# Count matrices of a graph kernel made and stored in one orientation, and read through transposing DMAs by the third sum

## The chip, the cores and the metric

The kernel runs on one core of one Trainium2 chip, as one launch. The metric is the device time of the launch in microseconds (us), median of several runs. Engines: PE is TensorE, which multiplies; DVE is VectorE; ACT is ScalarE; POOL is GpSimd; SP is SyncE, which here only issues DMAs.

## The reference, cut to what matters

Four graph layers over 3125 nodes and 53,125 directed edges, each with a residual. Two kinds of sums over edges come from one product: how many edges run from node s to node d.

```
def _sage(x, src, dst, Wn, bn, Wr):                     # layer 0, called twice
    agg = segment_sum(x[src], dst, num_segments=N)      # into dst
    ...
propagated = segment_sum(features[col] * w[:, None], row, num_segments=num_nodes)   # layer 2: into row = src
```

The first and second sum (both calls of `_sage`) run into dst, the third (layer 2) into src. Layers 1 and 3 are attention layers and are not touched.

## The kernel before, in words

Nodes lie in 25 tiles of 128. A **count matrix** is 128 x 128: how many edges lead from each node of one src tile to each node of one dst tile. It is the product of two one-hot matrices over up to 128 edges (`hot`, made on DVE: one for the src lanes, one for the dst lanes). A sum into dst is then, for each count matrix, three matmuls with it as the stationary operand (the rows of the features come in three bf16 parts), 128 x 64 each, added into `acc` in PSUM. A sum into src needs the same matrices with rows and columns exchanged. Matmul takes the stationary operand transposed, so "into dst" wants src on the partitions and "into src" wants dst there.

Eight count matrices make an **octet**. There are 131: 79 "first" octets (one matrix for each of the 625 pairs of tiles; the columns of `acc` are fixed numbers, matmuls on L1051) and 52 "later" ones (the edges beyond 128 of a pair; the columns are read from a table, `TENSOR_LOAD` on L1040, matmuls on L1047). The two kinds are mixed evenly, about first, first, later, first, later. An octet is made in two **quads** of four matrices, 261 quads in all (the last first octet holds one matrix).

Three stages use them, each between two barriers of all engines:

- **sort_dst** (`sort_and_multiply`) makes the matrices, adds the first sum, and stores the matrices in DRAM. For each quad DVE writes `hot` (L1172, two buffers), PE multiplies it twice (`multiply`, L1132): once for the dst orientation into the PSUM bank `made_dst`, once for src into `made_src`, one bank each. ACT copies both to SBUF (L1117, `held_dst` and `held_src`, three buffers each), and SP stores both (L1092) in `blocks_into_dst` and `blocks_into_src`. After the first quad of octet o, PE adds octet o-1 (`add`), which waits until ACT has copied its second quad.
- **sort_src** (`sort_and_sum`) loads `blocks_into_dst` again and adds the second sum.
- **gcn_sum** (`sum_blocks`) loads `blocks_into_src` octet by octet (`HeldBlocks`, four buffers; SP issues the load of octet o+4 when PE is done with octet o) and adds the third sum.

In sort_dst the edge records are also sorted by dst (class `Placing`). 52 groups of 1024 edges are spread over the octets by `spots`: a **slot**, every two or three octets. In a slot DVE works out the positions of one group and the one-hot matrices of the next (`dve_pick`, `dve_base`, `dve_hots`; L541 to L580, the last and longest being `same`, L550), and PE looks up the places (`pe_look`, 24 matmuls, L528 to L530) and counts what came before in the next group (`pe_before`, prefix products, 36 matmuls, L515 and L518). `pe_before` of group g+1 waits for `same` of group g+1. POOL then scatters the group's records, one indirect DMA (L686) for each of 8 x 52 = 416 chunks, behind a small gate instruction (L1183) that waits for the group's places (`dst_edges_slot`, L580).

Each engine runs its own instructions in the order written; waits on counting semaphores link them. The order on PE and DVE is that of the Python loops over octets.

## Time and profile before

| | us |
|---|---|
| median of 3 runs | 4261.19 (4260.78 to 4265.11) |
| the profiled execution, its own time | 4263.2 |
| its span | 4261.2 |
| PE, DVE, ACT, POOL busy | 2874.1, 2373.3, 812.3, 2186.0 |
| sort_dst, from 722.8 to 1519.6 | 796.8 |
| gcn_sum, from 3145.1 to 3439.5 | 294.4 |

Stages follow one another, so a stage's time is part of the whole. A row of a view names the engine, the line, the operation, and the tile that is written, with the tile that is read behind the arrow; buffer numbers are left out. "Idle before, releaser" is the time that an engine stood still before such instructions, and what ended it. PEclk is the granted clock of TensorE as a share of 2.4 GHz.

### The profile page before, as it was taken

To read this page: it belongs to the slowest core of one execution; us is meant where nothing else is said; L and a number is where in the kernel's file an instruction comes from. 1 tells how busy PE (TensorE), PEld (TensorE's weight loads), DVE (VectorE), ACT (ScalarE), POOL (GpSimd) and SP (SyncE) were. 2 spreads that over 40 slices of the span, in tenths; PEclk is the share of its full clock that TensorE was granted. 3 is DMA by queue.
4 is the path that set the end of the run, shared out by engine and by line. 5 is a ranking of instruction groups with operands and counts; after the bars stand their busy time and mean duration, and the time that the engine had idled before them with its cause. 6 is when DMAs were issued, how large, how long until landed. Compare 5 with 4: busy or idle time off the path is not lost. (4 is left out here: it accounts for less than half of the span.)

```text
span 4261.2 us, 97154 instructions
## 1 busy us (share of the span) xinstructions
PE 2874.1 (67%) x33372; PEld 2394.9 (56%) x33373; DVE 2373.3 (56%) x5708; ACT 812.3 (19%) x2097; POOL 2186.0 (51%) x2408
## 2 busy tenths in 40 slices
PE   4666664777777749999951466666459964666663
PEld 3545552666666638888841355555447753555553
DVE  7777776666666635555523466666420025666664
ACT  1222221333333321112110111111100011111111
POOL 1777771555555616767640377777000005777770
PEclk6555555666666665555555555555555555555555
DMA  2422211444444415655676244444024403333340
GB/s 69 138 75 70 67 52 47 141 141 141 141 141 140 137 56 156 167 162 164 171 75 17 71 100 100 100 100 96 5 60 121 119 25 92 96 98 95 98 90 9
DMA packets 452992, 419.99 MB, mean 99 GB/s; under 512 B 267719, under 2 KB 313420, under 8 KB 452704
## 3 DMA queue, kind: packets, MB, share of 16 engines
q1 hardware_dynamic: 374922, 339.92, 30.0%
q0 software_dynamic: 68096, 66.33, 7.5%
q10 hardware_dynamic: 9686, 9.60, 0.7%
q8 instruction: 217, 3.56, 0.4%
q14 instruction: 71, 0.58, 0.0%
HBM read 309.26 MB, written 106.34 MB: 98 GB/s over the span
## 5 line engine op out<-in xcount | busy, mean ns | idle before, releaser
L1575 POOL DMA_INDIRECT attend_pass_rows<-mix_values,attend_pass_rec x440 | 445.8, 1013 | 142.8 <-issue 140.8
L1575 POOL DMA_INDIRECT attend_pass_rows<-keys_values,attend_pass_rec x440 | 446.4, 1015 | 130.7 <-issue 125.6
L686 POOL DMA_INDIRECT by_dst<-dst_edges_rec,dst_edges_slot x416 | 429.6, 1033 | 140.1 <-issue 139.2
L686 POOL DMA_INDIRECT by_src<-src_edges_rec,src_edges_slot x416 | 403.7, 970 | 137.1 <-issue 136.5
L686 POOL DMA_INDIRECT by_pair<-pair_edges_rec,pair_edges_slot x416 | 400.7, 963 | 133.1 <-issue 133.1
L1566 POOL MEMSET attend_pass_gate<- 128x2 f32 x2 | 0.2, 99 | 731.7 <-POOLq L111 731.7
L1590 PE MATMUL attend_pass_bank<-attend_queries,attend_pass_turned 128*128 x2640 | 348.7, 234 | 7.4 <-issue 5.2
L1590 PEld LDWEIGHTS attend_pass_bank<-attend_queries,attend_pass_turned 128*128 128x128 bf16 x2640 | 274.5, 104 | 70.3 <-issue 9.5
L1596 PE MATMUL attend_pass_bank<-all_ident,attend_pass_logits 128*32 128x128 f32 (+1 forms) x110 | 42.5, 387 | 381.7 <-DVE attend_pass_logits L1838 201.2
L1172 DVE TENSOR_TENSOR sort_dst_hot<-all_firsts,all_lane_quads 128x1024 bf16<-128x1024 bf16 x157 | 109.0, 695 | 286.8 <-PE sort_dst_made_src L1132 286.8
L1117 ACT CAST sort_dst_held_dst<-sort_dst_made_dst 128x512 bf16<-128x512 f32 x261 | 152.7, 585 | 504.6 <-PE sort_dst_made_dst L1132 504.6
L1596 PEld LDWEIGHTS attend_pass_bank<-all_ident,attend_pass_logits 128*32 128x32 f32 (+1 forms) x110 | 10.5, 96 | 396.3 <-issue 186.4
L1047 PE MATMUL sage_acc<-all_parts,sort_dst_held_dst 128*128 x1248 | 174.0, 226 | 74.3 <-issue 73.2
L1609 PE MATMUL attend_acc<-attend_pass_sent,attend_pass_inner 128*128 128x68 bf16 (+1 forms) x2640 | 167.2, 246 | 71.0 <-DVE attend_pass_sent L1659 71.0
L1609 PEld LDWEIGHTS attend_acc<-attend_pass_sent,attend_pass_inner 128*128 128x128 bf16 x2640 | 149.6, 132 | 102.5 <-issue 102.4
L1047 PEld LDWEIGHTS sage_acc<-all_parts,sort_dst_held_dst 128*128 128x128 bf16 x1248 | 127.9, 102 | 128.5 <-issue 90.8
L1047 PE MATMUL gcn_acc<-all_parts,gcn_sum_held 128*128 x1248 | 173.9, 225 | 19.6 <-issue 18.2
L1132 PE MATMUL sort_dst_made_dst<-sort_dst_hot 128*128 128x128 bf16 x1041 | 165.3, 294 | 23.9 <-ACT sort_dst_held_dst L1117 23.7
L1617 PE MATMUL attend_pass_runs_bank<-attend_pass_ends,attend_pass_sent 128*68 128x2 bf16 (+1 forms) x2640 | 171.4, 197 | 0.0
L550 DVE SCALAR_TENSOR_TENSOR sort_pairs_same<-sort_pairs_key_rows,sort_pairs_keys,sort_pairs_fixed 128x128 bf16<-128x128 f32 x416 | 112.1, 342 | 103.9 <-ACT sort_pairs_keys L499 103.9
L1132 PE MATMUL sort_dst_made_src<-sort_dst_hot 128*128 128x128 bf16 x1041 | 169.2, 297 | 0.1
L1423 DVE TENSOR_TENSOR all_wide<-gcn_acc,all_scale 128x1600 f32<-128x1600 f32 x1 | 1.8, 1824 | 296.2 <-PEq L111 296.2
(641 smaller groups left out, 7270.2 us busy)
## 6 DMA issues: line engine op xcount, KB each, us to landing
blocks_into_dst<-sort_dst_held_dst SPq DMA_DIRECT2D x130, 256.0 KB, 2.1
blocks_into_src<-sort_dst_held_src SPq DMA_DIRECT2D x130, 256.0 KB
sort_src_held<-blocks_into_dst SPq DMA_DIRECT2D x130, 256.0 KB
gcn_sum_held<-blocks_into_src SPq DMA_DIRECT2D x130, 256.0 KB, 2.8
sort_pairs_key_rows<-pair_edges_key_rows SPq DMA_DIRECT2D x52, 512.0 KB
sort_dst_key_rows<-dst_edges_key_rows SPq DMA_DIRECT2D x52, 512.0 KB
sort_src_key_rows<-src_edges_key_rows SPq DMA_DIRECT2D x52, 512.0 KB
edge_terms<-sort_src_terms SPq DMA_DIRECT2D x110, 128.0 KB
```

The source lines that it names most:

```text
L550: last = nc.vector.scalar_tensor_tensor(self.same[b][:, u, :], self.key_rows[b][:, u * P:(u + 1) * P], self.keys[b][:, u:u + 1], self.earlier,
L686: nc.gpsimd.indirect_dma_start(out=out, out_offset=bass.IndirectOffsetOnAxis(ap=e.place[:, c:c + 1], axis=0), in_=e.rec[:, c, :], in_offse ...
L1047: last = nc.tensor.matmul(sums[:, bass.ds(to[j], D)], block[:, j, :], parts[:, part, :, :].rearrange("p t f -> p (t f)")[:, bass.ds(frm[j] ...
L1117: nc.scalar.copy(held[c][b][:, low:high, :], made_ps[c][:, 0:high - low, :]).then_inc(kept[c], 1)
L1132: last = nc.tensor.matmul(made_ps[c][:, j, :], hot[i % 2][:, 1 - c, :, j], hot[i % 2][:, c, :, j], start=True, stop=True)
L1172: nc.vector.tensor_tensor(hot[i % 2][:], places[:, :, t:t + QUAD].unsqueeze(2).to_broadcast([P, 2, P, QUAD]), k.lane_quads[:].unsqueeze(1) ...
L1423: nc.vector.tensor_tensor(out, sums, scale[:].unsqueeze(2).to_broadcast([P, NT, D]), ALU.mult).then_inc(scaled, 1)
L1575: nc.gpsimd.indirect_dma_start(out=w.rows[b][:, u, :], out_offset=None, in_=table, in_offset=bass.IndirectOffsetOnAxis(ap=rec[b][:, u, 0:1 ...
L1590: last = nc.tensor.matmul(front.asked(u), turned[b][:, u, :], queries[:, j, bass.ds(to[u], front.asks)], start=(j == 0), stop=(j == 2))
L1596: nc.tensor.transpose(logits_ps, w.logits[:], k.ident[:]).then_inc(logits_turned, 1)
L1609: last = nc.tensor.matmul(flat(acc[:])[:, bass.ds(to[u], W)], inner[b][:, u, :], sent[b][:, j, u, :], start=False, stop=True, skip_group_c ...
L1617: last = nc.tensor.matmul(runs_ps[:, u, :], sent[b][:, j, u, :], ends[b][:, u, :], start=(j == 0), stop=(j == 2))
```

## The change

Count matrices are made in one orientation only. `multiply` has one product per matrix, written in turn to two PSUM banks (`made_ps[i % 2]`), and waits for ACT's copy of the quad before last. ACT copies and SP stores one set, `blocks`. `hot` has four buffers, so that DVE waits for the product of four quads back. `pe_before` moves from the slot's octet to the following octet, ahead of its first `multiply`. gcn_sum reads `blocks` with a transposing DMA (`dma_start_transpose`) in place of a plain load; sort_src reads the same `blocks` plainly, as before.

```diff
--- before.py
+++ after.py
@@ -1058,27 +1058,26 @@
+    HOTS, HELD = 4, 3
     with ExitStack() as ctx:
         at = Stage(nc, ctx, name)
         gate = at.sb("gate", [P, 2])
         before_bank, look_bank = at.ps("before_ps", [P, BANK]), at.ps("look_ps", [P, BANK])
         fixed = before_bank[:, BANK - 2 * P - 32:BANK]
         placing = Placing(at, nc, k, e, r, before_bank, look_bank, fixed, False)
-        hot = at.sb2("hot", [P, 2, P, QUAD], BF16)
-        held = [[at.sb(f"held_{n}{b}", [P, U, P], BF16) for b in range(3)] for n in ("src", "dst")]
-        made_ps = [at.ps(f"made_{n}", [P, QUAD, P]) for n in ("src", "dst")]
+        hot = [at.sb(f"hot{b}", [P, 2, P, QUAD], BF16) for b in range(HOTS)]
+        held = [at.sb(f"held{b}", [P, U, P], BF16) for b in range(HELD)]
+        made_ps = at.ps2("made", [P, QUAD, P])
         moved = [at.gather_sem(f"moved{b}") for b in range(2)]
         gated, fixed_in = at.sem("gated"), at.sem("fixed_in")
-        hots, summed = at.sem("hots"), at.sem("summed")
-        made, kept = at.sem2("made"), at.sem2("kept")
-        stored = [at.sem(f"stored{c}{b}") for c in range(2) for b in range(3)]
+        hots, made, kept, summed = at.sem("hots"), at.sem("made"), at.sem("kept"), at.sem("summed")
+        stored = [at.sem(f"stored{b}") for b in range(HELD)]
         block = at.block()
         slots = spots(G)
-        by_end = [table.rearrange("(o p) w -> o p w", p=P) for table in blocks]
-        each_end = (DST, SRC)
+        by_octet = blocks.rearrange("(o p) w -> o p w", p=P)
         def stores_of(b, o):
-            return 16 * len(range(b, o, 3))
+            return 16 * len(range(b, o, HELD))
         @block.sync
         def _(sp):
@@ -1086,13 +1085,11 @@
             for o in range(OCTETS):
                 if o in slots and slots[o] < G - 2:
                     placing.sp(sp, slots[o], slots[o] % 2)
-                n = octet(o)[2]
-                for c in each_end:
-                    sp.wait_ge(kept[c], quads_before(o + 1))
-                    sp.dma_start(by_end[c][o][:, 0:n * P], flat(held[c][o % 3][:, 0:n, :])).then_inc(stored[3 * c + o % 3], 16)
-            for c in range(2):
-                for b in range(3):
-                    sp.wait_ge(stored[3 * c + b], stores_of(b, OCTETS))
+                n, b = octet(o)[2], o % HELD
+                sp.wait_ge(kept, quads_before(o + 1))
+                sp.dma_start(by_octet[o][:, 0:n * P], flat(held[b][:, 0:n, :])).then_inc(stored[b], 16)
+            for b in range(HELD):
+                sp.wait_ge(stored[b], stores_of(b, OCTETS))
             for b in range(2):
                 sp.wait_ge(moved[b], 16 * U * (G // 2))
@@ -1105,16 +1102,14 @@
             for o in range(OCTETS):
                 if o in slots and slots[o] + 2 < G:
                     placing.act(act, slots[o] + 2, slots[o] % 2)
-                n, b = octet(o)[2], o % 3
-                if o >= 3:
-                    act.wait_ge(summed, o - 2)
-                    for c in range(2):
-                        act.wait_ge(stored[3 * c + b], stores_of(b, o))
+                n, b = octet(o)[2], o % HELD
+                if o >= HELD:
+                    act.wait_ge(summed, o - HELD + 1)
+                    act.wait_ge(stored[b], stores_of(b, o))
                 for low in range(0, n, QUAD):
                     i, high = quads_before(o) + low // QUAD, min(n, low + QUAD)
-                    for c in each_end:
-                        act.wait_ge(made[c], i + 1)
-                        nc.scalar.copy(held[c][b][:, low:high, :], made_ps[c][:, 0:high - low, :]).then_inc(kept[c], 1)
+                    act.wait_ge(made, i + 1)
+                    nc.scalar.copy(held[b][:, low:high, :], made_ps[i % 2][:, 0:high - low, :]).then_inc(kept, 1)
         @block.tensor
         def _(pe):
@@ -1125,23 +1120,22 @@
             def multiply(i, n):
                 pe.wait_ge(hots, i + 1)
-                for c in each_end:
-                    if i > 0:
-                        pe.wait_ge(kept[c], i)
-                    for j in range(n):
-                        last = nc.tensor.matmul(made_ps[c][:, j, :], hot[i % 2][:, 1 - c, :, j], hot[i % 2][:, c, :, j], start=True, stop=True)
-                    last.then_inc(made[c], 1)
+                if i > 1:
+                    pe.wait_ge(kept, i - 1)
+                for j in range(n):
+                    last = nc.tensor.matmul(made_ps[i % 2][:, j, :], hot[i % HOTS][:, SRC, :, j], hot[i % HOTS][:, DST, :, j], start=True, stop=True)
+                last.then_inc(made, 1)
             def add(o):
-                pe.wait_ge(kept[DST], quads_before(o + 1))
-                add_octet(nc, pairs, parts, acc, held[DST][o % 3], o, DST).then_inc(summed, 1)
+                pe.wait_ge(kept, quads_before(o + 1))
+                add_octet(nc, pairs, parts, acc, held[o % HELD], o, DST).then_inc(summed, 1)
             for o in range(OCTETS):
                 if o in slots:
-                    g = slots[o]
-                    placing.pe_look(pe, g, g % 2)
-                    if g + 1 < G:
-                        placing.pe_before(pe, g + 1, (g + 1) % 2)
+                    placing.pe_look(pe, slots[o], slots[o] % 2)
+                if o - 1 in slots and slots[o - 1] + 1 < G:
+
+                    placing.pe_before(pe, slots[o - 1] + 1, (slots[o - 1] + 1) % 2)
                 n = octet(o)[2]
                 multiply(quads_before(o), min(n, QUAD))
                 if o > 0:
@@ -1167,9 +1161,9 @@
                 places = pairs.laters if octet(o)[0] else pairs.firsts
                 for low in range(0, n, QUAD):
                     i, t = quads_before(o) + low // QUAD, octet(o)[1] + low
-                    if i > 1:
-                        dve.wait_ge(made[SRC], i - 1)
-                    nc.vector.tensor_tensor(hot[i % 2][:], places[:, :, t:t + QUAD].unsqueeze(2).to_broadcast([P, 2, P, QUAD]),
+                    if i >= HOTS:
+                        dve.wait_ge(made, i - HOTS + 1)
+                    nc.vector.tensor_tensor(hot[i % HOTS][:], places[:, :, t:t + QUAD].unsqueeze(2).to_broadcast([P, 2, P, QUAD]),
                                             k.lane_quads[:].unsqueeze(1).to_broadcast([P, 2, P, QUAD]), ALU.is_equal).then_inc(hots, 1)
             placing.dve_pick(dve, G - 1, (G - 1) % 2)
@@ -1190,14 +1184,18 @@
     COPIES = 4
-    def __init__(self, at, nc, blocks):
+    def __init__(self, at, nc, blocks, turned=False):
+        self.turned = turned
         self.nc, self.blocks = nc, blocks.rearrange("(o p) w -> o p w", p=P)
         self.held = [at.sb(f"held{b}", [P, U, P], BF16) for b in range(self.COPIES)]
         self.loaded, self.used = [at.sem(f"held_loaded{b}") for b in range(self.COPIES)], at.sem("held_used")
     def sp_load(self, sp, o):
         n, b = octet(o)[2], o % self.COPIES
-        sp.dma_start(flat(self.held[b][:, 0:n, :]), self.blocks[o][:, 0:n * P]).then_inc(self.loaded[b], 16)
+        if self.turned:
+            sp.dma_start_transpose(self.held[b][:, 0:n, :], self.blocks[o][:, 0:n * P]).then_inc(self.loaded[b], 16)
+        else:
+            sp.dma_start(flat(self.held[b][:, 0:n, :]), self.blocks[o][:, 0:n * P]).then_inc(self.loaded[b], 16)
     def sp_start(self, sp):
         for o in range(self.COPIES):
@@ -1311,7 +1309,7 @@
     with ExitStack() as ctx:
         at = Stage(nc, ctx, name)
-        held = HeldBlocks(at, nc, blocks)
+        held = HeldBlocks(at, nc, blocks, turned=True)
         block = at.block()
         @block.sync
@@ -2241,7 +2239,7 @@
         buckets.count, buckets.place, buckets.first = (sb(f"bucket_{n}", [P, NT]) for n in ("count", "place", "first"))
         pairs.firsts, pairs.laters, pairs.offsets = sb("firsts", [P, 2, FIRSTS], BF16), sb("laters", [P, 2, CH], BF16), sb("pair_offsets", [1, 2, CH], I32)
         edge_terms = dram("edge_terms", (P * CA, D))
-        blocks = [dram(f"blocks_into_{n}", (OCTETS * P, U * P), BF16) for n in ("src", "dst")]
+        blocks = dram("blocks", (OCTETS * P, U * P), BF16)
         parts = sb("parts", [P, 3, NT, D], BF16)
         thirds = [parts[:, j, :, :] for j in range(3)]
         summed, own = wide[:, :, 0:D], wide[:, :, D:P]
@@ -2341,7 +2339,7 @@
             node_stage(nc, "own0", k, own0)
             with ExitStack() as sums:
                 acc = sums_of(sums, "sage2")
-                sort_and_sum(nc, "sort_src", k, e_src, outof, by_src, filled[1], 16 * 20, pairs, parts, acc, blocks[DST], DST, EdgeTerms(nc, k, c.mix, by_dst, edge_terms))
+                sort_and_sum(nc, "sort_src", k, e_src, outof, by_src, filled[1], 16 * 20, pairs, parts, acc, blocks, DST, EdgeTerms(nc, k, c.mix, by_dst, edge_terms))
                 scale_sums(nc, "sage2_mean", acc, scale, summed)
         for r, n in zip(rows, ("dst", "src")):
             r.link, r.node, r.ends, r.inner = sb(f"link_{n}", [P, CA + 1]), sb(f"node_{n}", [P, 4]), sb(f"ends_{n}", [P, CA, 2]), sb(f"inner_{n}", [P, CA])
@@ -2394,7 +2392,7 @@
         node_stage(nc, "start2", k, start2, roots=2)
         with ExitStack() as sums:
             acc = sums_of(sums, "gcn")
-            sum_blocks(nc, "gcn_sum", k, pairs, parts, acc, blocks[SRC], SRC)
+            sum_blocks(nc, "gcn_sum", k, pairs, parts, acc, blocks, SRC)
             scale_sums(nc, "gcn_scale", acc, scale, summed)
         linear(nc, "gcn", k, wide, c.gcn, D, c.gcn_bias, tall)
```

How PE's order moves, around the second slot of sort_dst (g = 1 at octet 2). First the kernel before, from the second quad of octet 1 on; the 24 rows of `pe_look` are cut to three:

```order
L1132 MATMUL sort_dst_made_src<-sort_dst_hot 128x128 x4
L528 MATMUL sort_dst_look_ps<-sort_dst_base_high,sort_dst_turned 128x25
L529 MATMUL sort_dst_look_ps<-sort_dst_base_rest,sort_dst_turned 128x25
L530 MATMUL sort_dst_look_ps<-all_ones,sort_dst_same 128x25
...
L515 MATMUL sort_dst_before_ps<-sort_dst_tiles,sort_dst_lanes 128x25 x28
L518 MATMUL sort_dst_before_ps<-sort_dst_tiles,sort_dst_lanes 128x25 x8
L1132 MATMUL sort_dst_made_dst<-sort_dst_hot 128x128 x4
L1132 MATMUL sort_dst_made_src<-sort_dst_hot 128x128 x4
L1051 MATMUL sage_acc<-all_parts,sort_dst_held_dst 128x64 x24
```

Then the changed kernel at the same place, one octet further to where the prefix products now stand:

```order
L528 MATMUL sort_dst_look_ps<-sort_dst_base_high,sort_dst_turned 128x25
L529 MATMUL sort_dst_look_ps<-sort_dst_base_rest,sort_dst_turned 128x25
L530 MATMUL sort_dst_look_ps<-all_ones,sort_dst_same 128x25
...
L1126 MATMUL sort_dst_made<-sort_dst_hot 128x128 x4
L1051 MATMUL sage_acc<-all_parts,sort_dst_held 128x64 x24
L1126 MATMUL sort_dst_made<-sort_dst_hot 128x128 x4
L515 MATMUL sort_dst_before_ps<-sort_dst_tiles,sort_dst_lanes 128x25 x28
L518 MATMUL sort_dst_before_ps<-sort_dst_tiles,sort_dst_lanes 128x25 x8
L1126 MATMUL sort_dst_made<-sort_dst_hot 128x128 x4
L1040 TENSOR_LOAD all_pair_offsets x2
```

The src product is gone from each quad, and the prefix products stand behind one add and two products more than before.

On SP, all of gcn_sum between two branches of the program, first the kernel before, then the changed one:

```order
L1317 UNCONDITIONAL_BRANCH
L1200 DMA gcn_sum_held<-blocks_into_src 128x1024 x129
L1200 DMA gcn_sum_held<-blocks_into_src 128x128
L1200 DMA gcn_sum_held<-blocks_into_src 128x1024
L1312 UNCONDITIONAL_BRANCH
```

```order
L1315 UNCONDITIONAL_BRANCH
L1196 DMA_TRANSPOSE gcn_sum_held<-blocks 128x8x128 x129
L1196 DMA_TRANSPOSE gcn_sum_held<-blocks 128x1x128
L1196 DMA_TRANSPOSE gcn_sum_held<-blocks 128x8x128
L1310 UNCONDITIONAL_BRANCH
```

The count and the places of the loads stay; each turns eight blocks of 128 x 128 on its way.

## Rows read from the trace of the kernel before

**Rows 1.** Busy time by stretch: sort_dst, sort_src, gcn_sum (us busy, instructions in brackets).

```profile
core 0: us, PE busy (x) PEld busy (x) DVE busy (x) ACT busy (x) POOL busy (x), PEclk, DMA share, GB/s
722.80:1519.60 796.80, 617.47 (x8325) 535.14 (x8325) 484.70 (x1342) 284.57 (x572) 439.47 (x468) 0.65 0.43 138
1587.00:2200.00 613.00, 577.65 (x7237) 494.56 (x7235) 332.16 (x1092) 115.05 (x383) 414.82 (x468) 0.53 0.58 161
3145.10:3439.50 294.40, 273.98 (x3127) 224.47 (x3127) 0.00 (x0) 0.00 (x0) 0.00 (x0) 0.58 0.42 118
```

**Rows 2.** The products on PE in sort_dst: busy us, mean ns | idle before.

```profile
L1132 PE MATMUL sort_dst_made_src<-sort_dst_hot 128*128 128x128 bf16 x1041 | 169.2, 297 | 0.1
L1132 PE MATMUL sort_dst_made_dst<-sort_dst_hot 128*128 128x128 bf16 x1041 | 165.3, 294 | 23.9 <-ACT sort_dst_held_dst L1117 23.7
```

**Rows 3.** Waits in sort_dst, all engines: us in total, times, longest us.

```profile
DVE sort_dst_hot L1172 <- PE sort_dst_made_src L1132: 288.0, 157, 5.5
POOL sort_dst_gate L1183 <- DVE dst_edges_slot L580: 225.9, 48, 20.7
...
PE sort_dst_before_ps L515 <- DVE sort_dst_same L550: 82.6, 28, 5.4
PE sage_acc L1047 <- issue: 73.2, 52, 2.3
...
PE sort_dst_made_dst L1132 <- ACT sort_dst_held_dst L1117: 23.7, 80, 0.3
...
DVE sort_dst_base L559 <- PE sort_dst_before_ps L518: 1.3, 1, 1.3
```

**Rows 4.** Timeline of PE over two octets: start us, us, engine, line.

```profile
1122.11 0.65 PE L1132 MATMUL sort_dst_made_src<-sort_dst_hot 128*128 128x128 bf16 x4
1122.58 1.46 PE L1051 MATMUL sage_acc<-all_parts,sort_dst_held_dst 128*128 128x64 bf16 x24
1123.85 0.64 PE L1132 MATMUL sort_dst_made_dst<-sort_dst_hot 128*128 128x128 bf16 x4
1124.31 0.65 PE L1132 MATMUL sort_dst_made_src<-sort_dst_hot 128*128 128x128 bf16 x4
1125.25 0.63 PE L1132 MATMUL sort_dst_made_dst<-sort_dst_hot 128*128 128x128 bf16 x4 [0.30 <-ACT sort_dst_held_dst L1117]
1125.70 0.65 PE L1132 MATMUL sort_dst_made_src<-sort_dst_hot 128*128 128x128 bf16 x4
1127.94 3.30 PE L1047 MATMUL sage_acc<-all_parts,sort_dst_held_dst 128*128 x24 [1.59 <-issue]
1131.23 0.63 PE L1132 MATMUL sort_dst_made_dst<-sort_dst_hot 128*128 128x128 bf16 x4
```

**Rows 5.** The issuing of scatters on POOL, first gate and last scatter.

```profile
734.73 0.21 POOL L1183 TENSOR_TENSOR sort_dst_gate<-sort_dst_gate 128x1 f32<-128x1 f32 x1 [20.66 <-DVE dst_edges_slot L580]
...
1518.63 0.95 POOL L686 DMA_INDIRECT by_dst<-dst_edges_rec,dst_edges_slot  x1 [0.31 <-issue]
```

**Rows 6.** gcn_sum: times of its loads to landing; then SP's waits.

```profile
DMA to landing us min/median/max: 1.8/2.8/4.6
...
SPq L1200 <- PE gcn_acc L1047: 167.6, 50, 4.1
SPq L1200 <- PE gcn_acc L1051: 71.8, 77, 2.3
```

**Rows 7.** DMA from 2200 to 2262 us (mark_dst): busy tenths in 40 slices, packets.

```profile
DMA  0000099999999999999999999900000000000000
...
DMA packets 56385, 0.23 MB, mean 4 GB/s; under 512 B 56384, under 2 KB 56384, under 8 KB 56384
```

**Rows 8.** DMA in sort_dst, by queue.

```profile
q1 hardware_dynamic: 52022, 107.35, 40.5%
q0 software_dynamic: 13280, 0.88, 1.8%
```

## Prediction

> **What bounds the kernel now.** I read the page for the stages, then for each of the two stages that change the busy time by stretch, the waits by engine, and a piece of the timeline. Stages stand one behind another, so what is saved in one is saved in all. sort_dst takes 796.8 us, gcn_sum 294.4 [rows 1].
>
> In gcn_sum nothing but PE computes: it is busy 274.0 of 294.4 us [rows 1], one octet in 294.4 / 131 = 2.25 us. SP waits 167.6 + 71.8 = 239 us for PE to free a buffer, and a load lands in 2.8 us (4.6 at most) [rows 6]. So PE is the bound and the loads have room.
>
> In sort_dst no engine is full: PE 617, DVE 485, POOL 439 of 797 us [rows 1]. What counts is who waits for whom. DVE waits 288.0 us for PE to free a `hot` buffer, POOL 225.9 us for the places that DVE works out, so both stand behind PE [rows 3]. PE itself waits 82.6 us for `same` ahead of the prefix products, 73.2 us at the 52 later octets (the table load), and 23.7 us for ACT's copy [rows 3]. PE and its waits set the stage.
>
> **The change part by part, sort_dst.**
>
> *One product in place of two.* In the timeline a quad's product holds PE for 0.46 to 0.47 us (1122.11 to 1122.58, 1123.85 to 1124.31) [rows 4]; the means of 297 ns are pipelined spans [rows 2] and would count double. From the product of one quad to the next that needs ACT's copy it takes 1.40 us (1123.85 to 1125.25), of which PE waits 0.30 [rows 4]. Now from the second quad of octet o-1 to the add of o-1. Before: 1.40 + 2 x 0.465 = 2.33 us. After: two products, 0.93 us, and then the add waits until the copy is there, again 1.40 us after the quad's start. Saved: 0.93 us at each of 79 first octets, 73 us. The 23.7 us for ACT are not saved apart; they come back as 0.47 us ahead of the add, and that is in the 1.40.
>
> *Later octets.* The table load can be issued once the src product is off (1125.70) and the first matmul comes 2.24 us later (1127.94) [rows 4]. Before: 1.85 + 2.24 = 4.09 us from the second quad. After, the load stands behind the wait for the copy: 1.40 + 2.24 = 3.64. Saved 0.45 us, and 0.46 + 0.23 = 0.69 where a slot lies between; 0.5 on the mean, 52 times: 26 us.
>
> *Two banks.* They take the wait for the last copy off the product, which is in these sums. ACT has 285 of 797 us of work [rows 1] and loses half of its copies.
>
> *Later prefix products, four `hot` buffers.* `pe_before` of the next group stands one octet later, and DVE can be four quads ahead, so `same` is done when PE comes to it. Of the 82.6 us, 5.4 are at the start of the stage (the longest) [rows 3] and stay: 77 us saved. The 36 matmuls remain, but they now stand between the second quad and the next first one, where PE would wait 0.47 us for the copy: 51 x 0.47 = 24 us more. The move makes a new wait: `dve_base` needs the later prefix products, and behind it on DVE stand the one-hot matrices of the next group and the quads' `hot`, and POOL behind the places. With slots two octets apart DVE may wait there, 1 to 2 us in half of the slots; PE has up to four quads in hand meanwhile, 2 x 1.4 us and an add, which covers it.
>
> *Sum for PE:* 73 + 26 + 77 + 24 = 200 us.
>
> *What is late next.* POOL runs from 734.73 to 1519.58, 784.9 us, and waits in it for places 225.9 - 20.7 = 205.2 us [rows 3, 5]. The rest, 579.7 us or 11.15 us for each group's eight scatters and its gate, stays. So POOL cannot give more than 205 us. DVE has 797 - 288 = 509 us with its small waits and is not the bound. PE and POOL come out 5 us apart, so a hiccup of either shows, and the last group's scatters start only behind the last pick. For both I give back 7 us, an estimate between nothing and one group's 11.15. sort_dst: 193 us saved.
>
> *Stores.* SP issues 131 stores less, about 34 MB of the 107 MB on its queue at a DMA share of 40.5% [rows 8]. Nobody waits for them: 0.
>
> **gcn_sum.** No row shows a transposing DMA; its price is bounded. Lower end: that of the plain load, which takes 42% of the engines in 294.4 us [rows 1], 0.94 us an octet. If the source is read in rows of 256 bytes, an octet is 1024 packets, 64 for each of 16 engines. The queue of sort_dst gives 0.405 x 795 x 16 / 52,022 = 99 ns for packets of 2 KB, the scatters 0.018 x 795 x 16 / 13,280 = 17 ns for 66 bytes [rows 8]; between them 25 ns for 256 bytes, 1.6 us an octet. Upper ends: mark_dst fetches single words, 56,384 packets in 21 slices of 1.55 us, 32.6 us, or 9.2 ns for each packet of an engine [rows 7]. Written in pieces of 32 bytes an octet is 512 for each engine, 4.7 us; written in single elements, 8192, 75 us. I take 1.6 us, since the instruction is made for whole blocks and its rows are long. That is below 2.25 us an octet, and with four buffers a load has the time of about three octets, 6.8 us, to land, against 2.8 plus 0.7. So it is hidden but for the first: +2 us.
>
> The Trainium skill speaks on both sides. "DMA: Bandwidth & Descriptors", section "Latency and other measured facts", gives 261 GB/s for a transposing DMA whose middle dimension isn't contiguous: 1.0 us for 256 KB, hidden too. "VectorE: DVE Perf Modes", section "The three transpose paths", gives 1309 ns for one block of 128 x 128 by DMA; eight in a row would be 10.5 us an octet, gcn_sum 1372 us, and the kernel about 5146 us. No run here shows either yet; it would be the third rival below at a higher price.
>
> **Total.** 4263.2 - 193 + 2 = 4072 us for an execution like the profiled one, whose own time lies 2.0 us above the median of the runs. Forecast: 4070 us. Its own range is 4050 (nothing given back, POOL less disturbed) to 4100.
>
> **The rivals.**
>
> 1. *The engines wait in turn* (13%). The new wait of DVE for the later prefix products costs what the move saves: the 77 us stay and only 123 are gained, so 4140. For it: DVE has 509 us of its own, POOL 580, PE about 597, in a stage of 604. Against it: DVE waits only 1.3 us in the whole stage for prefix products now [rows 3], and there are four buffers.
> 2. *Transposes follow one another* (13%). If one starts only when the last has landed, an octet costs the 2.8 us to landing [rows 6], gcn_sum 131 x 2.8 = 367 us, +73: 4070 + 71 = 4141. For it: one queue, and a unit that turns. Against it: a plain load may still be under way when the next is issued (2.8 us to landing at a pace of 2.25), and nothing in the program asks for less here.
> 3. *Slower than before* (11%): the transpose moves in small pieces. At 4.7 us an octet gcn_sum is 131 x 4.7 = 616 us, +321: 4389. It decides from (294 + 191) / 131 = 3.7 us an octet on. For it: turning 2-byte elements scatters what was one row over 128 partitions, and the strided fetch of mark_dst moves 0.23 MB in 32.6 us, 7 GB/s [rows 7], where gcn_sum has 118 [rows 1]. Against it: 3.7 us an octet is already four times the plain load's 0.94.
>
> **How the numbers follow.** Forecast 63%, the rivals 13, 13 and 11%. The range of 8 in 10 takes in the forecast and the two rivals around 4140: 4045 to 4165. A measurement of this kernel tells 0.2% (8.5 us) from no change. Faster by more: 88%, that is the forecast, both milder rivals and a sliver less. Within 0.2%: 2%, where the transpose costs just the gain. Slower: 10%.
>
> **What the profile would show.** Products of 1041 matmuls once, not twice; PE's wait for `same` near 5 us; DVE's wait for `hot` below 50 us; POOL's wait for places near 20 us after the first; the stage sort_dst near 604 us; gcn_sum 294 to 300 us with PE hardly waiting for a DMA, and a landing of 3 to 4 us. Wrong it would be through a landing above 6 us, an issue of one transpose that holds SP's queue longer than 2.25 us, or a DVE that waits over 100 us at `dve_base`.

## The result, and the profile after

| | before | after |
|---|---|---|
| median, us | 4260.98 (4258.93 to 4265.11) | 4102.88 (4097.84 to 4109.89) |
| ratio | | 0.9629 (95%: 0.9612 to 0.9646) |
| sort_dst, us | 796.8 | 642.9 |
| gcn_sum, us | 294.4 | 297.0 |

The changed kernel is 158.1 us faster. That is inside the range of 4045 to 4165, 33 us above the forecast of 4070, and 3 us above the 4050 to 4100 that the forecast gave for itself. Line numbers have moved: L1126 is the product, L1112 ACT's copy, L1166 `hot`, L1177 the gate, L1196 the load of gcn_sum. The stages by stretch, against [rows 1], gcn_sum both times from its first load to the end of its last matmul:

```profile
core 0: us, PE busy (x) PEld busy (x) DVE busy (x) ACT busy (x) POOL busy (x), PEclk, DMA share, GB/s
720.60:1363.50 642.90, 480.53 (x7284) 413.96 (x7284) 481.80 (x1342) 156.42 (x311) 504.17 (x468) 0.65 0.39 118
2988.70:3285.70 297.00, 272.93 (x3127) 223.69 (x3127) 0.00 (x0) 0.00 (x0) 0.00 (x0) 0.57 0.63 117
```

POOL is busy 504 us in sort_dst, where it was 439, though it has the same 468 instructions. The waits of that stage (engine, line and what it waited for: sum in us, times, longest), against [rows 3]:

```profile
ACT sort_dst_held L1112 <- PE sort_dst_made L1126: 415.7, 232, 7.5
POOL by_dst L686 <- issue: 123.8, 406, 4.6
PE sage_acc L1047 <- issue: 61.7, 52, 2.4
DVE sort_dst_base L559 <- PE sort_dst_before_ps L518: 35.5, 25, 1.9
PE sort_dst_made L1126 <- DVE sort_dst_hot L1166: 26.8, 22, 3.6
DVE sort_dst_same L550 <- DMA sort_dst_key_rows<-dst_edges_key_rows: 22.1, 24, 2.3
POOL sort_dst_gate L1177 <- DVE dst_edges_slot L580: 18.7, 1, 18.7
DVE sort_dst_hot L1166 <- PE sort_dst_made L1126: 13.3, 28, 2.7
```

DVE's 288 us for a free `hot` have become 13.3. POOL's gate waits once, at the start, where it waited 48 times. From then on POOL always finds its places ready, and nobody waits for POOL but the end of the stage: GpSimd looks like the bound now, which half_scatters tests below. The groups on POOL (busy us, mean ns of one):

```profile
L686 POOL DMA_INDIRECT by_dst<-dst_edges_rec,dst_edges_slot x416 | 476.8, 1146 | 126.9 <-issue 123.8 <-DVE dst_edges_slot L580 3.1
L1177 POOL TENSOR_TENSOR sort_dst_gate<-sort_dst_gate 128x1 f32<-128x1 f32 x52 | 27.4, 527 | 19.8 <-DVE dst_edges_slot L580 18.7
```

The same group before the change, on the page of that kernel:

```profile
L686 POOL DMA_INDIRECT by_dst<-dst_edges_rec,dst_edges_slot x416 | 429.6, 1033 | 140.1 <-issue 139.2
```

A scatter takes 1146 ns where it took 1033, 47 us in all. The mean hides two kinds. A piece of the timeline of the changed kernel, DVE first (start, length, engine, line; xN are N in a row):

```profile
910.52 1.28 DVE L1166 TENSOR_TENSOR sort_dst_hot<-all_laters,all_lane_quads 128x1024 bf16<-128x1024 bf16 x2
911.73 2.63 DVE L1166 TENSOR_TENSOR sort_dst_hot<-all_firsts,all_lane_quads 128x1024 bf16<-128x1024 bf16 x4
914.28 0.36 DVE L571 TENSOR_TENSOR sort_dst_picked<-sort_dst_look_ps,sort_dst_tiles 128x200 f32<-128x200 f32 x1
...
920.45 1.28 DVE L1166 TENSOR_TENSOR sort_dst_hot<-all_laters,all_lane_quads 128x1024 bf16<-128x1024 bf16 x2
921.66 0.68 DVE L1166 TENSOR_TENSOR sort_dst_hot<-all_firsts,all_lane_quads 128x1024 bf16<-128x1024 bf16 x1
```

And POOL in the same stretch:

```profile
910.41 0.96 POOL L686 DMA_INDIRECT by_dst<-dst_edges_rec,dst_edges_slot  x1 [4.58 <-issue]
911.68 2.77 POOL L686 DMA_INDIRECT by_dst<-dst_edges_rec,dst_edges_slot  x1 [0.30 <-issue]
914.76 0.96 POOL L686 DMA_INDIRECT by_dst<-dst_edges_rec,dst_edges_slot  x1 [0.30 <-issue]
...
920.80 1.58 POOL L1177 TENSOR_TENSOR sort_dst_gate<-sort_dst_gate 128x1 f32<-128x1 f32 x1
```

Six one-hot instructions (L1166) run without a gap from 910.52 to 914.36. The scatter issued at 911.68 ends at 914.45, just behind the last of them, after 2.77 us; its neighbours take 0.96. The gate at 920.80, 0.2 us of work, ends at 922.38 behind the run that ends at 922.34. Over the stage 42 scatters take more than 1.8 us, the longest 3.85; before the change one did, 2.09. One-hot instructions come in longer runs now because DVE has four `hot` buffers to fill when a slot is over, and PE frees some while it fills them: 23 runs have six instructions, where before the change the longest, 52 of them, had two.

What counts is where a scatter begins. All 49 scatters above 1.3 us begin inside such a run, and they end 0.07 to 0.14 or 0.83 to 0.86 us behind its end. The 48 that begin ahead of a run and are overtaken by it take 0.96 us in the mean, as the one at 910.41 does. Time above 0.96 us adds up to 78 us over the 416 scatters, where it was 31: that is the difference of 47.

In gcn_sum, against [rows 6] (queue, issue durations in ns min/median/max, landing in us min/median/max):

```profile
L1196 SPq DMA_TRANSPOSE gcn_sum_held<-blocks x131: 1129/1307/2694, 2988.7 to 3276.1; - x131
...
DMA to landing us min/median/max: 2.2/3.6/5.5
```

```profile
q1 hardware_dynamic: 137440, 34.13, 61.7%
```

The second block gives packets, MB and share of 16 engines in 2988.7 to 3289.0. SP still waits 79.1 + 71.3 us for PE to free a buffer, so the loads keep their room; it was 239 us. The stage is 2.6 us longer, and most of that lies at its start: PE waits longer ahead of the first octet and of the first later one. The changed kernel:

```profile
2992.74 2.97 PE L1051 MATMUL gcn_acc<-all_parts,gcn_sum_held 128*128 128x64 bf16 x48 [2.10 <-DMA gcn_sum_held<-blocks]
2998.09 3.36 PE L1047 MATMUL gcn_acc<-all_parts,gcn_sum_held 128*128 x24 [2.39 <-issue]
```

The kernel before:

```profile
3147.76 2.74 PE L1051 MATMUL gcn_acc<-all_parts,gcn_sum_held 128*128 128x64 bf16 x48 [0.70 <-DMA gcn_sum_held<-blocks_into_src]
3151.54 3.38 PE L1047 MATMUL gcn_acc<-all_parts,gcn_sum_held 128*128 x24 [1.04 <-issue]
```

### The profile page after: what moved, and what is told of

It is laid out like the page before. It is cut to its first block and busy times, and to the rows that moved or that the text cites. A ratio compares the mean times of both kernels' runs of the same rounds, so it can differ in the third digit from the quotient of the medians.

```text
span 4108.1 us, 94544 instructions
## 1 busy us (share of the span) xinstructions
PE 2734.8 (67%) x32331; PEld 2269.1 (55%) x32332; DVE 2370.4 (58%) x5708; ACT 683.9 (17%) x1836; POOL 2255.8 (55%) x2408
## 5 line engine op out<-in xcount | busy, mean ns | idle before, releaser
L686 POOL DMA_INDIRECT by_dst<-dst_edges_rec,dst_edges_slot x416 | 476.8, 1146 | 126.9 <-issue 123.8
L1112 ACT CAST sort_dst_held<-sort_dst_made 128x512 bf16<-128x512 f32 x261 | 151.5, 585 | 415.7 <-PE sort_dst_made L1126 415.7
L1047 PE MATMUL sage_acc<-all_parts,sort_dst_held 128*128 x1248 | 173.8, 220 | 63.0 <-issue 61.7
L1047 PEld LDWEIGHTS sage_acc<-all_parts,sort_dst_held 128*128 128x128 bf16 x1248 | 125.8, 101 | 119.1 <-issue 79.5
L1047 PE MATMUL gcn_acc<-all_parts,gcn_sum_held 128*128 x1248 | 174.0, 225 | 21.8 <-issue 20.5
L1126 PE MATMUL sort_dst_made<-sort_dst_hot 128*128 128x128 bf16 x1041 | 160.5, 294 | 26.9 <-DVE sort_dst_hot L1166 26.8
L1047 PEld LDWEIGHTS gcn_acc<-all_parts,gcn_sum_held 128*128 128x128 bf16 x1248 | 127.9, 102 | 69.3 <-issue 31.7
L1615 PEld LDWEIGHTS attend_pass_runs_bank<-attend_pass_ends,attend_pass_sent 128*68 128x68 bf16 (+1 forms) x2640 | 162.1, 165 | 5.5
```

The costliest lines, as they stand in the source:

```text
L686: nc.gpsimd.indirect_dma_start(out=out, out_offset=bass.IndirectOffsetOnAxis(ap=e.place[:, c:c + 1], axis=0), in_=e.rec[:, c, :], in_offse ...
L1047: last = nc.tensor.matmul(sums[:, bass.ds(to[j], D)], block[:, j, :], parts[:, part, :, :].rearrange("p t f -> p (t f)")[:, bass.ds(frm[j] ...
L1112: nc.scalar.copy(held[b][:, low:high, :], made_ps[i % 2][:, 0:high - low, :]).then_inc(kept, 1)
L1126: last = nc.tensor.matmul(made_ps[i % 2][:, j, :], hot[i % HOTS][:, SRC, :, j], hot[i % HOTS][:, DST, :, j], start=True, stop=True)
L1615: last = nc.tensor.matmul(runs_ps[:, u, :], sent[b][:, j, u, :], ends[b][:, u, :], start=(j == 0), stop=(j == 2))
```

## The experiments

**Theory A.** sort_dst is bound by GpSimd, and GpSimd is slower than in the profile before because DVE's one-hot instructions, both inputs in SBUF, hold up its scatters while they run, the longer in a row the worse. **Rivals.** B: PE or DVE bounds the stage (the new wait at `dve_base`, 35.5 us), and the scatters only stretch into the time. C: of the three edits in the stage one does the work and the others cost. For gcn_sum: the 2.6 us are the price of transposing, or something else. Experiments are edits of the changed kernel; each is compared with the kernel before on the same chip, and the experiments of different chips by that ratio. Stage times, waits and durations come from one profiled execution of each kernel. "Stage" is from the first prefix product to the end of the last scatter of sort_dst, 642.2 us in the changed kernel.

**half_scatters**: is POOL the bound? Half of the scatters are left out, so later stages work on an incomplete list, and only sort_dst is read.

```diff
-                scatter_group(nc, e, out, g, moved)
+                scatter_half(nc, e, out, g, moved)     # 4 of a group's 8 chunks, in sort_dst alone
```

> The changed kernel with only the first four of each group's eight scatters into the dst-sorted list left in (208 of 416 left out, so later stages read default records there). Theory A: GpSimd is the bound of sort_dst, so the stage falls from 643 us to what TensorE and VectorE need, 580 to 605 us. Theory B (TensorE or VectorE is the bound): it stays at 640.

Measured: ratio 0.9499 (0.9485 to 0.9514), 4048.07 us; stage 574.2 us. POOL waits for places again, 52 times:

```profile
POOL sort_dst_gate L1183 <- DVE dst_edges_slot L580: 291.5, 52, 18.7
```

So with POOL unloaded PE and DVE need 574 us, 6 less than the lower end expected, and in the changed kernel POOL sets the other 68. B falls.

**hots_apart**: what makes POOL slow? DVE gives each quad's one-hot instruction singly between parts of a slot's placing work (behind the pick, behind `base`, before `turned`, in the middle of `same`), in place of all behind it. The work is the same, DVE's order alone changes.

```diff
+                        hot_quad()                     # behind dve_pick
...
-                        placing.dve_hots(dve, g + 1, (g + 1) % 2, (g + 1) // 2)
-                for low in range(0, n, QUAD): ...      # this octet's quads
+                            hot_quad()
+                            placing.dve_hots_apart(dve, g + 1, (g + 1) % 2, (g + 1) // 2, hot_quad)
+                while given[0] < quads_before(o + 1):
+                    hot_quad()
```

> The changed kernel with another order on VectorE alone: the one-hot matrices of the quads (L1166) stand singly between the parts of the placing work, not four to six in a row. Theory A (sort_dst now lasts as long as GpSimd's scatters, and these are stretched by runs of one-hot instructions, which read two tensors in SBUF): the mean scatter falls from 1146 ns to about 1030 ns, the gates from 527 ns to about 200, and sort_dst from 643 us by 40 to 65 us to 580 to 603; the kernel about 4050. Theory B (the scatters are slow for another reason, such as more DMA traffic in less time, or the stage is set by VectorE and TensorE waiting for each other): the scatters keep 1146 ns and the stage stays within 10 us of 643.

Measured: ratio 0.9548 (0.9535 to 0.9561), 4071.18 us (4067.4 to 4077.63, 5 runs). The stage takes 597.8 us:

```profile
719.60:1317.50 597.90, 479.65 (x7284) 409.12 (x7284) 473.05 (x1342) 156.12 (x311) 459.03 (x468) 0.67 0.43 126
```

```profile
L706 POOL DMA_INDIRECT by_dst<-dst_edges_rec,dst_edges_slot x416 | 442.5, 1064 | 127.6 <-issue 122.6 <-DVE dst_edges_slot L600 5.1
L1209 POOL TENSOR_TENSOR sort_dst_gate<-sort_dst_gate 128x1 f32<-128x1 f32 x52 | 16.6, 319 | 19.7 <-DVE dst_edges_slot L600 18.5
```

POOL's busy time falls by 45 us and the stage by 44, both towards what A expected: scatters take 1064 ns where about 1030 was expected, the gates 319 where it was 200, and the kernel is 21 us above the expected 4050. One scatter is above 1.8 us (1.93), in place of 42, but 77 are above 1.3 in place of 49: each single one-hot instruction holds one up a little. PE now waits 24.2 us for `same` and DVE 77.4 us for `hot`, which POOL hides. This is the fastest complete kernel of the study; it beats both, by 0.8% the changed one.

**psum_operand**: is it the second SBUF input? The constant operand of `hot` is read from a PSUM bank, where it is float32, and for which the second product bank is given up.

```diff
+            nc.vector.tensor_copy(made_ps[1][:]..., k.lane_quads[:]...).then_inc(copied, 1)
...
-    ... k.lane_quads[:].unsqueeze(1).to_broadcast([P, 2, P, QUAD]), ALU.is_equal)
+    ... made_ps[1][:]....unsqueeze(1).to_broadcast([P, 2, P, QUAD]), ALU.is_equal)
```

> The changed kernel with one input of the one-hot instruction (the lane numbers) read from a PSUM bank in float32, so that it reads only one tensor in SBUF; the bank is that of the second product, so products use one bank. Theory A (two SBUF inputs block the scatters): the scatters take 960 ns each and none takes over 1.3 us, while the one-hot instruction itself goes from 690 ns to about 1210, which makes VectorE the bound: 261 x 0.52 = 136 us on its 510, sort_dst 650 to 680 us. Theory B (any work of VectorE slows the scatters): their mean stays above 1.1 us.

Measured: ratio 0.9618 (0.9604 to 0.9633), 4100.24 us; stage 628.1.

```profile
L686 POOL DMA_INDIRECT by_dst<-dst_edges_rec,dst_edges_slot x416 | 407.3, 979 | 141.4 <-issue 141.1 <-DVE dst_edges_slot L580 0.3
L1180 POOL TENSOR_TENSOR sort_dst_gate<-sort_dst_gate 128x1 f32<-128x1 f32 x52 | 10.0, 193 | 77.9 <-DVE dst_edges_slot L580 76.2 <-issue 0.4
```

```profile
L1169 DVE TENSOR_TENSOR sort_dst_hot<-all_firsts,sort_dst_made 128x1024 bf16<-128x1024 bf16 x157 | 181.9, 1214 | 0.0
```

DVE runs the same number of one-hot instructions, each longer (1214 ns for 688), and yet no scatter takes over 1.13 us. 188 scatters begin inside a run of them, and the longest of these takes 0.97. The gain is lost again on DVE, which has 133 us more to do (304 us of one-hot instructions in place of 171) and is busy 605 of the 628 us; POOL now waits 76.2 us for places, PE 50.6 us for `hot`. The stage was expected at 650 to 680 us and came out below.

The edit also slows the instruction down, so by itself it doesn't tell the second SBUF input from the fast pace. The kernel before has rows that do:

```profile
935.23 0.37 DVE L564 TENSOR_TENSOR sort_dst_base_rest<-sort_dst_base,sort_dst_base_high 128x200 bf16<-128x200 f32 x1
935.34 1.12 POOL L686 DMA_INDIRECT by_dst<-dst_edges_rec,dst_edges_slot  x1 [0.47 <-issue]
```

L564 reads two tensors in SBUF and is no faster than L571 (0.37 and 0.36 us), which has the same size and one input in PSUM. The 48 scatters that begin inside L564 take 1.12 us in the mean, the 24 inside L571 0.96. So two SBUF inputs hold a scatter without the fast pace, and the hardware part of A holds. They aren't the only case: L546, one tensor and a column of scalars, all in SBUF, holds too. 18 scatters begin inside it in the changed kernel and take up to 1.23 us. Whether its pace or its column does that isn't shown.

The Trainium skill has this rule: "SBUF — State Buffer", section "Who interferes with whom", says that a VectorE instruction with two SBUF inputs contends with a GpSimd instruction that reads SBUF, that the shared ports are locked by one of the two, and that the order of issue decides which one waits. The traces agree on the scatters: 2.77 us for 0.96 when one begins inside the run, ending with it, and 0.96 when it begins ahead. The section adds, as inferred, that `tensor_tensor` takes only the read interface and descriptor generation needs the write interface. The indirect scatters here are held all the same (1146 ns mean against 979); an indirect scatter also reads its places from SBUF, and which part of it is held isn't shown.

**one_product, two_hots, three_hots, early_prefix**: the edits of the stage apart.

```diff
-    HOTS, HELD = 4, 3
+    HOTS, HELD = 2, 3          # two_hots and one_product; 3 in three_hots
...
-                if o - 1 in slots and slots[o - 1] + 1 < G:     # early_prefix and one_product:
-                    placing.pe_before(pe, slots[o - 1] + 1, ...)
+                    if slots[o] + 1 < G:                        # in the slot's own octet
+                        placing.pe_before(pe, slots[o] + 1, ...)
...
-    made_ps[i % 2]             # one_product alone: one bank,
+    made_ps[0]                 # and the product waits for the last copy
```

> One orientation and transposing loads as in the changed kernel, but one PSUM bank, two one-hot buffers and the prefix products in the slot's own octet, as before. Theory A (the products' direct saving is only part; waits of VectorE and TensorE for each other make the rest): sort_dst 720 to 735 us against 797 before and 642 changed, GpSimd waits for places again by 130 us or more, scatters at 1030 to 1080 ns; the kernel about 4190. Theory B (leaving out one product is all that counts): within 15 us of the changed kernel.

> The changed kernel with two one-hot buffers in place of four. Theory A: VectorE again waits for each product before it may write the next quad but one, so sort_dst is 690 to 715 us and the kernel 4155 to 4180; the scatters are short again (1030 ns), as one-hot instructions no longer run in a row. Theory B (buffers don't matter, GpSimd sets the stage): 642 us or less.

> The changed kernel with the prefix products back in the slot's own octet, ahead of its product. Theory A (GpSimd sets the stage): GpSimd had no waits to spare, so the stage gets longer only where places come late; TensorE's wait for the same matrix comes back in part, 10 to 40 us, and sort_dst is 643 to 665 us. Theory B (the later prefix products were worth their 77 us and more): 700 us or more.

> The changed kernel with three one-hot buffers in place of four. Theory A (the length of a run of one-hot instructions is what stretches a scatter): runs of at most three, scatters 1080 to 1130 ns, sort_dst 620 to 640 us, the kernel 4080 to 4100. Theory B (the fourth buffer is needed): slower than the changed kernel's 4103 by 20 us or more.

| | ratio (95%) | stage | scatter ns | DVE for `hot` | PE for `same` | POOL for places |
|---|---|---|---|---|---|---|
| one_product | 0.9824 (0.9808 to 0.984) | 716 | 1095 | 212.6 | 87.7 | 125.4 |
| two_hots | 0.9773 (0.9756 to 0.9789) | 693 | 1045 | 182.8 | 5.7 | 123.4 |
| three_hots | 0.9654 (0.9641 to 0.9667) | 637 | 1175 | 40.0 | 6.2 | 18.6 |
| early_prefix | 0.9647 (0.9633 to 0.9662) | 631 | 1156 | 36.4 | 11.4 | 18.6 |
| changed kernel | 0.9629 (0.9612 to 0.9646) | 642 | 1146 | 13.3 | 5.3 | 18.7 |

One product with the transposing load is worth 1.8%, later prefix products and the second bank on top of it 0.5%, and the third and fourth `hot` buffer another 1.4%. From three buffers on the stage is POOL's, and what the rest saves isn't seen: with the prefix products back in the slot's octet the time is the same within the intervals, and its stage of 631 us lies below the 643 to 665 expected. PE's wait for `same` is nearly gone even so (11.4 us, 5.2 of them at the start), since DVE, no longer held at `hot`, has `same` ready. But PE stands 100.7 us at the later octets (L1047) in place of 61.7, which POOL hides. In two_hots the wait for `same` is gone too, by the move, and PE waits 108.2 us for `hot` instead (60.6 in one_product). one_product came out 4 us under its range for the stage (720 to 735), with scatters of 1095 ns where 1080 was the most expected.

three_hots was to show scatters between 1080 and 1130 ns in runs of at most three; they took 1175. The trace shows that its runs weren't that short: 49 have four instructions, since PE frees a buffer while DVE fills the others. And 90 scatters begin inside a run, in place of 50. They take 1.89 us in the mean, in place of 2.43. Fewer long holds and more short ones add up to 90 us above 0.96, in place of 78. So the length of the runs doesn't set the loss alone: it is the time left in the run when a scatter begins, over all that begin inside one.

**apart_early**: hots_apart with the prefix products in the slot's octet, as in early_prefix. If two improvements that cost nothing add up, this is as fast as hots_apart.

> hots_apart with the prefix products back in the slot's own octet. Theory A (GpSimd sets the stage at either place of the prefix products, as early_prefix showed with 631 us against 642): sort_dst 590 to 615 us, the kernel 4060 to 4090. Theory B (with the scatters shorter TensorE's wait for the same matrix comes back): 640 us or more, the kernel above 4110.

Measured: ratio 0.9821 (0.9807 to 0.9834), 4188.27 us, 117 us slower than hots_apart (by the ratios 116); stage 714.

```profile
DVE sort_dst_hot L1181 <- PE sort_dst_made L1146: 214.3, 128, 2.9
POOL sort_dst_gate L1208 <- DVE dst_edges_slot L600: 139.3, 49, 18.8
...
PE sort_dst_before_ps L515 <- DVE sort_dst_same L570: 103.9, 50, 4.9
```

Theory A of this run missed this, and B came true. PE waits at the prefix products for `same`, and `same` now stands on DVE behind one-hot instructions that wait for a buffer that PE's next products free: the two wait in turn. (In this kernel and in hots_apart the lines behind L553 stand 20 further down.) So the later prefix products are worth nothing in the changed kernel's order of DVE, and 117 us in the order that suits GpSimd.

**plain_loads, thin_turned, thin_plain**: the transposing load. The thin kernels add one of the three parts in gcn_sum, so PE no longer covers the loads.

```diff
-        held = HeldBlocks(at, nc, blocks, turned=True)
+        held = HeldBlocks(at, nc, blocks)             # plain_loads and thin_plain
+        held.count = 1                                # thin_turned and thin_plain
```

> The changed kernel with plain loads in gcn_sum (the matrices then lie the wrong way round for the third sum). If the transposes are hidden behind TensorE, gcn_sum falls from 300 us by 3 to 7 us, and the kernel by as much.

> The changed kernel with two of the three bf16 parts left out of the third sum (gcn_sum), so that TensorE needs about 0.8 us an octet and the transposing loads set the pace. Theory A (an octet holds SP's queue for its 1.3 us and the 16 DMA engines for 1.4): gcn_sum 1.4 to 1.6 us an octet, 185 to 210 us. Theory B (transposes follow one another at 3.6 us from issue to landing): 470 us.

> As thin_turned, with plain loads in place of transposing ones (the matrices then lie the wrong way round for this sum). Both theories: the loads take 0.94 us an octet, TensorE about 0.8 to 1.0, so 125 to 150 us; the difference to thin_turned is the price of transposing when nothing hides it.

plain_loads: 4114.81 us, ratio 0.9653 (0.9637 to 0.967); gcn_sum 293.8 us from the first load to the last matmul where the changed kernel has 296.9, landing 2.8 us for 3.6. The whole kernel doesn't show those 3 us; its sort_dst took 639.9. The transposes are hidden but for those 3 us. With less to cover them (one execution each) gcn_sum takes 218 us turned, 1.66 us an octet, and 170 us plain, 1.30; the whole kernels 4032.99 and 3982.84 us. Both came out of their ranges on the high side (turned 185 to 210 us expected, plain 125 to 150), and neither is the pace of the loads alone. In thin_plain PE is busy 100 us and stands 66 at the later octets, and it waits only 3 us for loads by the profile; SP waits 105 us for PE. In thin_turned SP still waits 75 us for PE. The queues of thin_turned and of thin_plain in 2986 to 3220:

```profile
q1 hardware_dynamic: 137440, 34.13, 77.6%
```

```profile
q1 hardware_dynamic: 18864, 34.12, 45.7%
```

DMA time per octet is 0.776 x 234 / 131 = 1.39 us against 0.82, and the pace 0.37 us slower: 48 us for 131. Since PE sets the pace of thin_plain, 48 us is what this kernel would lose with thin sums, not the full price of turning.

## Why the prediction was right, and what it mis-sized

- **Stage bound.** "POOL cannot give more than 205 us" was right as a limit. But the sum had PE as the later one, 597 us against 592 for POOL, and it is the other way round: PE and DVE can do 574 us (half_scatters), and POOL took 642. PE's side came out 23 us better than the sum and POOL's 50 us worse. The number fell inside the range because the range was drawn to take in two rivals around 4140, and neither of them occurred; the loss has another cause, which no rival named.
- **The mis-sized term** is "the rest, 579.7 us or 11.15 us for each group's eight scatters and its gate, stays". From the first gate (730.71) to the end of the last scatter (1362.88), less 3.1 us of waits, POOL took 629.1 us, 12.10 a group, 49 more: (1146 - 1033) x 416 = 47, the gates (27.4 - 9.9) = 17.5, and 15.4 less between them. The 15.4 have a simple cause: the first scatter of a group follows 0.47 us behind a gate that had to wait and 0.16 us behind one that hadn't, and 48 gates no longer wait. They were never part of POOL's fixed work. I took a duration from a profile in which DVE paused at `hot` 157 times, and removed just those pauses. The part for it in "I give back 7 us" was far too small. In hots_apart POOL takes 582.7 us by the same count (729.62 to 1317.42, less 5.1), 11.2 a group, and the kernel 4071 us, where 4070 was forecast. That is in part luck: the scatters still take 13 us and the gates 7 us more than before the change, and nearly 17 us less of pauses makes up for them.
- **The 77 and 24 us of the later prefix products** are not what made this kernel faster. The `same` wait did fall to 5.3 us as said, but early_prefix has 11.4 without the move: the freed `hot` buffers do it as well, since DVE's 288 us of waiting were also what made `same` late. What the move saves beyond that, 39 us of PE's standing at the later octets, POOL hides. The rival that DVE and PE wait in turn did not occur here (35.5 us at `dve_base`, bearable), but was real: apart_early is that case, in the other order.
- **One product.** Right in direction; one_product gives 81 us of stage (797 to 716) where two terms of the sum say 99, its gcn_sum being as after. Part of the shortfall may be the clock, which goes between 1.2 and 2.4 GHz: the mean granted clock of that stage is 0.58 of the full one, where the kernel before and the changed one have 0.65, and PE's busy time there is 505 us for the same 7284 matmuls, where the changed kernel's is 481. No run holds the clock fixed.
- **gcn_sum.** "+2" was +2.6 in this one execution, and 3 by plain_loads. The estimate of 1.6 us an octet (64 packets of 256 bytes for each engine at 25 ns) met 1.39 to 1.41, the landing 3.6 us the "3 to 4". The Trainium skill's 1309 ns for one block ("VectorE: DVE Perf Modes", "The three transpose paths") can't be multiplied by eight: eight blocks in one instruction come every 1.66 us in thin_turned. The Trainium skill's 261 GB/s ("DMA: Bandwidth & Descriptors", "Latency and other measured facts") gives an estimate of 1.0 us an octet, which is nearer and still below the 1.39. Rivals 2 and 3 did not occur, since a landing of 3.8 us at a pace of 1.66 in thin_turned means that they overlap.

The stage corrected, by POOL alone: 796.8 - 205.2 = 591.6, plus 49.4 for the slower groups, plus 3.1 of waits, less 1.9 because the first gate comes 10.0 us after the start where it came 11.9: 642.2. This only books what was measured and isn't a second test. The span then is 4261.2 - 154.6 + 2.6 = 4109.2 us, and 4108.1 was measured; the other stages hold the 1.1. What stays open: why PE's side came out 23 us better than its sum, why some held scatters end 0.07 us behind a run and others 0.83, and what three pauses of POOL between two scatters are (1.5, 2.1 and 4.6 us; the kernel before has three of 2.1).

## What to carry to other kernels

An engine's duration measured while its neighbour pauses isn't its duration once the pause is removed: where GpSimd and VectorE share a stage, ask what runs beside each scatter after the change, and read the longest ones, not the mean. Once a stage is bound by an engine, edits for the others show nothing alone, yet may be what a better order needs; try them in that order before dropping them. Interleaving the instructions that hold GpSimd up, one at a time, cost other waits that GpSimd hid, and gave back 0.8%.

## What the runs showed of the hardware

- One indirect scatter on GpSimd takes 0.96 us in the median, and up to 3.85 us when it begins inside a row of `tensor_tensor` with both inputs in SBUF; the hold lasts over several instructions of the row (2.77 us beside instructions of 0.66). One that begins ahead of the row takes 0.96. With one input of the row in PSUM those inside it took 0.97 at most.
- That input in PSUM costs VectorE: 1214 ns for 128 x 1024 bf16 in place of 688.
- The first scatter behind a gate on GpSimd follows after 0.47 us if the gate had waited for its semaphore, and after 0.16 if not (48 and 51 times).
- A transposing DMA of 128 x 1024 bf16 holds SP's queue 1307 ns in the median, up to 2694, where the plain load of plain_loads holds it 320; its reads are 256-byte packets, 137,440 for 131 loads in place of 18,864.
